# Second layer of a graph network: the spill tile is added to the own rows on GpSimd before TensorE turns them

## The diff under test

In L1 GpSimd adds the spill tile to the scaled own rows in place, at the end of its step for the next block, and signals `spill_added`. TensorE's `sums` waits in L1 for that signal instead of `own_scaled`, and turns four tiles instead of eight. The other phases are as before.

```diff
 STAGES = {
     "slot_scale": (L1,),
+    "spill_added": (L1,),
...
+            def add_spill(k):
+
+                after_loads(pool, L1, k)
+                after(pool, "own_scaled", L1, k)
+                pool.tensor_tensor(seed[:, k.s3, :], seed[:, k.s3, :], sm[:, k.s3, :], ALU.add).then_inc(stage["spill_added"], 1)
+
             def dense_gru(k):
+                if k.first():
+                    add_spill(k)
                 if k.back(9).exists():
                     power(L1, k.back(9), rs, ve, 0, "var_eps", "rstd")
...
                 if k.back(3).exists():
                     keep_scales(k.back(3))
+                if k.back(-1).exists():
+                    add_spill(k.back(-1))
...
             def sums(ph, k, into):
 
                 after(pe, "hot", ph, k)
-                after(pe, "own_scaled", ph, k)
+                after(pe, "spill_added" if ph == L1 else "own_scaled", ph, k)
                 after_rows(pe, ph, k)
-                rest = sm[:, k.s3, :]
-                for t in (rest, own_scaled_of(ph, k)):
+                parts = (own_scaled_of(ph, k),) if ph == L1 else (sm[:, k.s3, :], own_scaled_of(ph, k))
+                for i, t in enumerate(parts):
                     for a in range(A):
-                        nc.tensor.matmul(sub(into, a), sub(t, a), ident[:, :], start=t is rest and a == 0, stop=False,
+                        nc.tensor.matmul(sub(into, a), sub(t, a), ident[:, :], start=i == 0 and a == 0, stop=False,
                                          is_transpose=True, skip_group_check=True)
```

## The program it belongs to

```python
msg_e = nodes[edge_src] @ W_msg.T + b_msg
messages = segment_sum(msg_e, edge_dst)
msg = messages + mean(nodes, axis=0)
gi, gh = msg @ w_ih.T + b_ih, nodes @ w_hh.T + b_hh
r, z = sigmoid(i_r + h_r), sigmoid(i_z + h_z)
n = tanh(i_n + r * h_n)
h_next = (1 - z) * n + z * nodes
out = layer_norm(h_next, ln_gamma, ln_beta) + messages
# and around it: x = layernorm(x + out)
```

## Where the time went without the edit

| | before |
|---|---|
| time, median of 3 (lowest to highest) | 3583.69 us (3581.69 to 3586.14) |
| time of the profiled execution | 3580.38 us |
| its span | 3578.6 us |
| TensorE matmul busy | 2981.0 us (83%) |
| VectorE busy | 3064.9 us (86%) |
| ScalarE busy | 2632.8 us (74%) |
| GpSimd busy | 2369.1 us (66%) |

### Profiler output for the unedited kernel

How to read it: one execution, slowest core, us unless ns; L and a number is a source line. 1 busy time by engine, 2 the same in 40 slices (tenths; PEclk the granted TensorE clock), 3 DMA queues, 4 the chain that set the end, 5 groups by cost and what they waited for, 6 DMA issues and landing times.

```text
span 3578.6 us, 92476 instructions
## 1 busy us (share of the span) xinstructions
PE 2981.0 (83%) x18530; PEld 2302.7 (64%) x18579; DVE 3064.9 (86%) x12770; ACT 2632.8 (74%) x8576; POOL 2369.1 (66%) x2580
## 2 busy tenths in 40 slices
PE   6927748888859999999998699996888688868886
PEld 2315538777746656656664599995777577757776
DVE  9999979999957888888888588885888588869999
ACT  7915538888837888888888588876999698964443
POOL 4000028998856767767775577767888688868886
PEclk9959979999979999999999799998999899989999
DMA  8000038887832332333331589887999799979997
GB/s 311 0 0 1 0 98 236 230 236 235 236 94 85 102 103 93 103 102 94 103 102 57 172 283 283 282 264 233 330 329 330 246 329 327 328 248 318 314 315 254
DMA packets 384707, 698.66 MB, mean 195 GB/s; under 512 B 64129, under 2 KB 69327, under 8 KB 384575
## 3 DMA queue, kind: packets, MB, share of 16 engines
q1 hardware_dynamic: 339454, 618.75, 52.2%
q0 software_dynamic: 45120, 78.47, 8.6%
HBM read 464.97 MB, written 232.01 MB: 195 GB/s over the span
## 4 chain that ended last, share of the span: by engine, by line
PE 48%; DVE 25%; issue 12%; DMA 5%; POOL 5%; ACT 2%; DVEq 2%; SPq 1%; ACTq 0%; POOLq 0%
PE bank L955 7%; PE bank L958 7%; DVE arena L1629 5%; DVE bn L1565 4%; DVE arena L1605 4%; PE bank L988 4%; PE bank L860 3%; DMA arena<-spill 3%; POOL rows_in L767 3%; PE bank L986 2%; PE bank L1043 2%; PE bank L1014 2%; PE bank L1017 2%; PE bank L1015 2%; PE bank L1023 2%
## 5 line engine op out<-in xcount | busy, mean ns | idle before, releaser
L955 PE MATMUL bank<-ident,arena 128*128 128x128 f32 x4704 | 632.8, 278 | 257.1 <-ACT arena L1146 96.0
L955 PEld LDWEIGHTS bank<-ident,arena 128*128 128x128 f32 x4704 | 519.9, 142 | 330.5 <-issue 219.4
L801 POOL TENSOR_TENSOR rs<-ve,powers 128x4 f32<-128x4 f32 x490 | 536.9, 1096 | 282.4 <-DVE ve L1577 275.9
L767 POOL DMA_INDIRECT rows_in<-y,idx_now x588 | 582.3, 990 | 150.5 <-issue 139.2
L958 PE MATMUL bank<-hot,rows_in 128*128 128x256 f32 x2352 | 610.5, 382 | 0.0
L1146 ACT ACTIVATE arena<-arena,own_c 128x128 f32<-128x128 f32 x1176 | 376.4, 395 | 225.5 <-DMA arena<-spill 223.4
L767 POOL DMA_INDIRECT rows_in<-x,idx_now x392 | 389.2, 993 | 113.1 <-issue 111.1
L988 PE MATMUL bank<-straight,arena 128*128 128x128 f32 x3136 | 461.5, 275 | 0.0
L988 PEld LDWEIGHTS bank<-straight,arena 128*128 128x128 f32 x3136 | 427.8, 192 | 41.9
L958 PEld LDWEIGHTS bank<-hot,rows_in 128*128 128x128 f32 x2352 | 404.8, 192 | 31.1
L1565 DVE BATCH_NORM_STATS2 bn<-arena 128x6 f32<-128x128 f32 x1960 | 422.8, 277 | 0.4
(11 more groups left out here) (320 smaller groups left out, 7369.1 us busy)
## 6 DMA issues: line engine op xcount, KB each, us to landing
arena<-spill SPq DMA_DIRECT2D x588, 256.0 KB
arena<-x SPq DMA_DIRECT2D x388, 256.0 KB
x<-arena SPq DMA_DIRECT2D x291, 256.0 KB
y<-arena SPq DMA_DIRECT2D x291, 256.0 KB
arena<-y SPq DMA_DIRECT2D x194, 256.0 KB
arena<-inv_rows SPq DMA_DIRECT2D x98, 256.0 KB, 4.8
spill<-zeros SPq DMA_DIRECT2D x1, 24960.0 KB, 67.3
arena<-in_x_dram SPq DMA_DIRECT2D x97, 256.0 KB
```

The costliest lines, as they stand in the source:

```text
L767: pool.indirect_dma_start(rows_in[:, k.slot, h, :], None, SOURCE[ph], bass.IndirectOffsetOnAxis(ap=idx_now[:, 0, k.slot, h:h + 1], axis=0) ...
L801: pool.tensor_tensor(out_[:, k.slot, :], in_[:, k.slot, :], powers[:, i, :], ALU.pow).then_inc(stage[gives], 1)
L955: nc.tensor.matmul(sub(into, a), sub(t, a), ident[:, :], start=t is rest and a == 0, stop=False, is_transpose=True, skip_group_check=True)
```

## Timing with the edit

Change in run time: +2.2%.

| | before | after |
|---|---|---|
| time, median of 3 (lowest to highest) | 3583.69 us (3581.69 to 3586.14) | 3662.21 us (3662.14 to 3664.95) |
| span of the profiled execution | 3578.6 us | 3660.5 us |
| TensorE matmul busy | 2981.0 us | 2974.3 us |
| VectorE busy | 3064.9 us | 3158.8 us |
| GpSimd busy | 2369.1 us | 2548.6 us |

The change makes the kernel slower: the ratio is 1.0221 (95% interval 1.0198 to 1.0244), 78.5 us. Neither the direction nor the range of the prediction held.

What follows compares the result with a forecast made beforehand. The bound was to pass from TensorE to GpSimd at 8.97 us a block against 9.28: 0.31 us times 98 blocks is 30 us, taken as 28 for late scaled own rows, giving 3556 us, range 3541 to 3584.

Steps and rivals of the forecast that it cites:

- TensorE sets the pace, and four of eight turned tiles are worth 0.44 us a block, 43 us in all: Second layer: TensorE, busy 199.42 of 200 us, would by itself take 8.84 instead of 9.28 us a block over 98 blocks.
- The addition takes 1.2 to 1.4 us: GpSimd's added 128x512 float32 addition a block, scaled from 128x640 operations of 1.38 to 1.67 us plus a fixed part.
- GpSimd needs 7.67 us for its other work, so 7.67 + 1.3 = 8.97 us a block: GpSimd's 8.74 us cycle less 1.07 us waiting, plus the addition, exceeds TensorE's 8.84 us, so GpSimd becomes the bound.
- The strongest way to the other side: Addition beside VectorE stretched to about 1.9 us, delaying the powers: 9.57 us a block, 3612 us; slower had chance 0.13.
- The sum is ready in time for TensorE: Second layer: GpSimd's sum is asked for a block ahead; TensorE needs it over 4 us after GpSimd's slot.

## Review

### Why the prediction was wrong

The main cause is contention between GpSimd and VectorE in a loop where GpSimd no longer had slack. While VectorE runs an operation that reads two tensors from SBUF, a gather issued on GpSimd that has just begun doesn't get on; and while GpSimd runs the new addition, small operations of VectorE don't get on, and GpSimd then waits for them. The number that shows it: with the full addition on GpSimd, but VectorE's five 128x512 two-source operations cut to four columns and one small 128x4 operation split into four with one source each, the kernel took 3538.6 us; with the small operation split alone, 3630.3 us; with neither, 3662.2 us. So of the distance between 3538.6 and 3662.2 us about 92 us are GpSimd's gathers held by VectorE, and 32 us, net, are VectorE held by the addition.

The gathers' lengths say the same. In the changed kernel, from 1200 to 1800 us, 107 of 117 gathers of scales began during a 128x512 two-source operation of VectorE; 106 of them ended 0.88 to 0.92 us after VectorE had gone on to its next operation. The ten that began elsewhere took 0.95 us. The gathers' data or the DMA queue would not line them up so.

Step by step, as the prediction put it:

- TensorE sets the pace, and four of eight turned tiles are worth 0.44 us a block, 43 us in all. Right for a kernel in which nothing else is slower: with the two-source operations cut, a block took 8.84 us and the kernel ended 45 us sooner. But with the addition in place and eight tiles turned again, the time was 3668.3 against 3662.2 us, so in the changed kernel TensorE didn't set the pace and this gain was not to be had.
- The addition takes 1.2 to 1.4 us. Right: 1.257 us. The Trainium skill, GPSIMD Engine Reference, section "Elementwise — side-by-side cycle accounting", puts a two-input addition at about 2.6 cycles an element at 1.2 GHz; by that, 512 elements are an estimated 1.1 us, somewhat under the 1.257 us of the trace.
- GpSimd needs 7.67 us for its other work, so 7.67 + 1.3 = 8.97 us a block. This step failed; the block came to 10.2 us. The sum took GpSimd's other work from one block, as if it kept its length when the engines shift against each other, and took all idle time as free to fill. The single block is the small part of the error: over many blocks the other work before was 7.8 us, and 7.8 + 1.26 = 9.06 us would still have been a gain. What the sum left out is the rest: the four gathers went from 4.03 to 4.91 us, and 0.62 us of the idle time for VectorE stayed, while powers and copies fell by about 0.27 us.
- Why the idle time stayed: GpSimd computes reciprocal roots as powers, and its next power needs a variance that VectorE computes right behind a 128x4 operation, the shift of the other norm, which itself waits for the last power. The prediction put the addition in that slot, where GpSimd had waited 1.07 us. But the shift took 1.37 us instead of 0.14: it ended with the addition. With the variance computed ahead of the shift the kernel took 3629.1 us, and with the shift split into four 128x1 operations 3630.3 us: 33 and 32 us came back. The split changed the sources and the width together, and which of the two frees it is open: in 40 of 61 blocks of the reordered kernel a 128x4 operation with one source was held for 1.43 us.
- Why the gathers grew: in the kernel before, the median gather of scales took 0.95 us. That wasn't for want of neighbours, since 72 of 130 began during a two-source operation; but most of these began near its end, or together with it and weren't held, and 102 of the 130 stayed under 1.1 us. In the changed kernel one gather of nearly every block starts together with the last of VectorE's two-source additions and takes 1.50 us. That was so as well with the addition on GpSimd cut to four columns (mean of the gathers of scales 1.37 us), a kernel that took 3552.4 us: there the 1.07 us that the shorter addition saved made up for it. With VectorE's one-hot operation (it builds the matrix that puts gathered rows in their columns) given two sources, that gather took 2.17 us and the kernel 3688.5 against 3630.3 us, though GpSimd's program was the same. That the engines fall into this step because TensorE no longer holds both back is likely, but argued and not shown: with the short addition TensorE was still busy 592.3 of 600 us.
- The strongest way to the other side was an addition stretched to 1.9 us by VectorE, 3612 us. The direction and the kind of cause were right, but the victim was another: the addition kept its 1.26 us, and what was stretched were VectorE's shift and GpSimd's gathers.
- The sum is ready in time for TensorE. Right in effect: TensorE had 1.4 us to spare in the changed kernel, not the over 4 us that was said.

That VectorE and the addition get in each other's way agrees with the Trainium skill, SBUF — State Buffer, section "Who interferes with whom": "A DVE instruction with two SBUF inputs contends with a GpSimd instruction that reads SBUF". By its section "Summary: rules for kernel authors", the one that issues second waits for the whole of the other. The shift, 1.37 us long, ends 0.02 us after the addition, as it would by that rule; but in the record it starts 0.10 us before the addition, so the recorded starts don't tell who waits. For gathers the section "Who interferes with whom" of the same page of the Trainium skill infers that such an operation of VectorE doesn't stall the writing of DMA descriptors; here indirect gathers issued by GpSimd were held by it, 2.17 and 1.50 us against 0.95, and the measurement decides. That they are held because they read their indices from SBUF is my reading, and no run shows it.

### What to carry to other kernels

Before work is moved to GpSimd, list what VectorE does at the same time and mark the operations with two sources in SBUF, and the small ones in SBUF behind which another engine waits. Here the first held GpSimd's gathers, and the second were held by GpSimd's addition, one with a single source too. So the idle time in the trace is not all free for an addition. Ask of each small operation that another engine needs whether it can run ahead of the slot, or be written in a form that isn't held; both gave back over 30 us here. And an engine's time a block, read while another engine sets the pace, is no constant: expect it to change once the pace passes on.

### What the runs showed of the hardware

- A 128x4 operation of VectorE with two sources in SBUF took 1.37 us beside a 1.25 us addition of GpSimd; as four 128x1 operations with one source and a scalar it took 0.57 us in all, beside the same addition.
- An operation with one source can be held too. The 128x4 float32 addition of a constant (`ve`) took 1.43 us where it began 0.14 us before GpSimd's addition, and 0.49 us instead of 0.15 to 0.17 where it began during it; both times it ended with the addition, within 0.04 us. The averages were not held (0.37 us for four, as always).
- An indirect gather of GpSimd took 0.94 to 0.96 us undisturbed (1.03 us for the first of a block). It took 1.50 us when it began with one 128x512 two-source operation of VectorE, and 2.17 us when two more of 128x256 followed without a gap. A gather that began during VectorE's one-source 128x256 operation was held as well, but that operation is short: with the five two-source operations cut, such a gather took 1.10 us and ended 0.90 us after VectorE had gone on to its next operation. Right behind a two-source operation the one-source one, cut or whole, made no difference (1.49 and 1.49 us).
- The hold has exceptions. In the kernel before, 13 gathers of scales began within 0.02 us of a two-source operation that another one followed, and took 0.94 to 0.95 us; VectorE's operation took 0.72 to 0.74 us there instead of 0.68 to 0.69.
- A gather that is under way doesn't hold VectorE: in the changed kernel 58 two-source 128x512 operations (L1723) began during a gather of rows and took 0.68 or 0.69 us, as elsewhere.
